# Gathering and normalising the first two groups of edge tiles during the setup of a graph network kernel

## What was changed

The first two groups (`EARLY` = 2, 27 tiles) are gathered from x itself, before the stores to `table0` are done, and are normalised in their ring places: VectorE takes their statistics and ScalarE applies them, as if they were two more chunks. Their indices are copied straight from TensorE's result and are not read back from `tile_src`. The gathers from `table0` begin at group 2, and only there GpSimd waits for the stores. Four of the six chunk buffers move behind the two groups in `ring`, the other two into `work`. TensorE's first product and the clearing on VectorE wait until all rows are normalised.

```diff
@@ -65,6 +65,9 @@
     CK = 7
     CHUNKS = -(-N // (P * CK))
     XB = 6
+
+
+    EARLY = 2
 
     def chunk_row(c):
         return min(c * P * CK, N - P * CK)
@@ -170,17 +173,14 @@
         fill_back = in_acc(P, i32)
         fill_zero = in_acc(P, i32)
 
-        halves6 = [in_acc(CK * 6).rearrange("p (j c) -> p j c", c=6) for k in range(2)]
-        mean2 = [in_acc(CK) for k in range(2)]
-        apart = [in_acc(CK) for k in range(2)]
-        squares = [in_acc(CK) for k in range(2)]
-        rstd = [in_acc(CK).rearrange("p (j o) -> p j o", o=1)[:, :, 0] for k in range(2)]
-        shift = [in_acc(CK).rearrange("p (j o) -> p j o", o=1)[:, :, 0] for k in range(2)]
+        halves6 = [in_acc(TG * 6).rearrange("p (j c) -> p j c", c=6) for k in range(2)]
+        mean2 = [in_acc(TG) for k in range(2)]
+        apart = [in_acc(TG) for k in range(2)]
+        squares = [in_acc(TG) for k in range(2)]
+        rstd = [in_acc(TG) for k in range(2)]
+        shift = [in_acc(TG) for k in range(2)]
         ACC_USED = at[0]
         assert ACC_USED <= BLOCKS * ACW
-
-        xbuf = [ring[:, c * CK * D:(c + 1) * CK * D].rearrange("p (j c) -> p j c", j=CK) for c in range(XB)]
-        assert XB * CK * D <= PLACES * RW
 
         ident = sb("ident", [P, P])
         iota = sb("iota", [P, P])
@@ -209,6 +209,26 @@
 
 
         work = sb("work", [P, 5136])
+
+        X_RING = EARLY * TG * RW
+        xflat = [ring[:, X_RING + c * CK * D:X_RING + (c + 1) * CK * D] for c in range(4)] + \
+                [work[:, c * CK * D:(c + 1) * CK * D] for c in range(XB - 4)]
+        xbuf = [t.rearrange("p (j c) -> p j c", j=CK) for t in xflat]
+        assert X_RING + 4 * CK * D <= PLACES * RW and 2 * CK * D <= 5136
+
+        def rows_in(c):
+
+            return CK if c < CHUNKS else TG - FRONT if c == CHUNKS else TG
+
+        def rows_ahead_of(c):
+            return sum(rows_in(i) for i in range(c))
+
+        def row_of(c, j):
+            if c < CHUNKS:
+                return xbuf[c % XB][:, j, :]
+            at = ((c - CHUNKS) * TG + TG - rows_in(c) + j) * RW
+            return ring[:, at:at + D]
+
         wat = [0]
 
         def in_work(width):
@@ -408,18 +428,19 @@
                             .then_inc(s_wload, 16)
 
             def deviations(c):
+                n = rows_in(c)
                 if c >= 2:
-                    act.wait_ge(s_h, CK * (c - 1))
+                    act.wait_ge(s_h, rows_ahead_of(c - 1))
                 act.wait_ge(s_st, c + 1)
-                nc.scalar.activation(rstd[c % 2][:, :], squares[c % 2], ACT.Ln, bias=eps[:, 0:1], scale=1.0 / D)\
+                nc.scalar.activation(rstd[c % 2][:, 0:n], squares[c % 2][:, 0:n], ACT.Ln, bias=eps[:, 0:1], scale=1.0 / D)\
                     .then_inc(s_ln, 1)
                 act.wait_ge(s_ln, c + 1)
-                nc.scalar.activation(rstd[c % 2][:, :], rstd[c % 2][:, :], ACT.Exp, scale=-0.5).then_inc(s_dev, 1)
+                nc.scalar.activation(rstd[c % 2][:, 0:n], rstd[c % 2][:, 0:n], ACT.Exp, scale=-0.5).then_inc(s_dev, 1)
 
             def normal(c):
                 act.wait_ge(s_sh, c + 1)
-                for j in range(CK):
-                    nc.scalar.activation(xbuf[c % XB][:, j, :], xbuf[c % XB][:, j, :], ACT.Relu,
+                for j in range(rows_in(c)):
+                    nc.scalar.activation(row_of(c, j), row_of(c, j), ACT.Relu,
                                          bias=shift[c % 2][:, j:j + 1], scale=rstd[c % 2][:, j:j + 1])\
                         .then_inc(s_h, 1)
 
@@ -438,6 +459,9 @@
                     normal(c - 1)
                 if c == 6:
                     columns()
+            for c in range(CHUNKS, CHUNKS + EARLY):
+                deviations(c)
+                normal(c)
 
         def pe_setup(pe):
 
@@ -530,26 +554,34 @@
                 return cols[0:NB, i:i + n]
 
             def statistics(c):
-                dve.wait_ge(s_xl[c % XB], (c // XB + 1) * 16)
-                h6 = halves6[c % 2]
-                for j in range(CK):
-                    if c and j == 3:
+                n = rows_in(c)
+                if c < CHUNKS:
+                    dve.wait_ge(s_xl[c % XB], (c // XB + 1) * 16)
+                else:
+                    for h in range(2):
+                        dve.wait_ge(s_rows0[h], landed(h, c - CHUNKS + 1))
+                    dve.wait_ge(s_mark0, (c - CHUNKS) * 32 + 16)
+                h6 = halves6[c % 2][:, 0:n, :]
+                apart_c, mean2_c, squares_c = apart[c % 2][:, 0:n], mean2[c % 2][:, 0:n], squares[c % 2][:, 0:n]
+                for j in range(n):
+                    if 0 < c < CHUNKS and j == 3:
                         shifts_of(c - 1)
-                    norm.mark(nc.vector.bn_stats(h6[:, j, :], xbuf[c % XB][:, j, :]))
+                    norm.mark(nc.vector.bn_stats(h6[:, j, :], row_of(c, j)))
 
                 norm.wait()
-                norm.mark(nc.vector.tensor_tensor(apart[c % 2], h6[:, :, 1], h6[:, :, 4], ALU.subtract))
-                norm.mark(nc.vector.tensor_tensor(mean2[c % 2], h6[:, :, 1], h6[:, :, 4], ALU.add))
-                norm.mark(nc.vector.tensor_tensor(squares[c % 2], h6[:, :, 2], h6[:, :, 5], ALU.add))
+                norm.mark(nc.vector.tensor_tensor(apart_c, h6[:, :, 1], h6[:, :, 4], ALU.subtract))
+                norm.mark(nc.vector.tensor_tensor(mean2_c, h6[:, :, 1], h6[:, :, 4], ALU.add))
+                norm.mark(nc.vector.tensor_tensor(squares_c, h6[:, :, 2], h6[:, :, 5], ALU.add))
                 norm.wait()
-                norm.step(nc.vector.scalar_tensor_tensor(apart[c % 2], apart[c % 2], D / 4.0, apart[c % 2], ALU.mult, ALU.mult))
-                nc.vector.tensor_tensor(squares[c % 2], squares[c % 2], apart[c % 2], ALU.add).then_inc(s_st, 1)
+                norm.step(nc.vector.scalar_tensor_tensor(apart_c, apart_c, D / 4.0, apart_c, ALU.mult, ALU.mult))
+                nc.vector.tensor_tensor(squares_c, squares_c, apart_c, ALU.add).then_inc(s_st, 1)
 
             def shifts_of(c):
+                n = rows_in(c)
                 if c >= 2:
-                    dve.wait_ge(s_h, CK * (c - 1))
+                    dve.wait_ge(s_h, rows_ahead_of(c - 1))
                 dve.wait_ge(s_dev, c + 1)
-                nc.vector.scalar_tensor_tensor(shift[c % 2][:, :], mean2[c % 2], -0.5, rstd[c % 2][:, :],
+                nc.vector.scalar_tensor_tensor(shift[c % 2][:, 0:n], mean2[c % 2][:, 0:n], -0.5, rstd[c % 2][:, 0:n],
                                                ALU.mult, ALU.mult).then_inc(s_sh, 1)
 
             def chunk(c):
@@ -712,7 +744,15 @@
             def sender_columns():
                 for n, (c, m) in enumerate(QUADS):
                     dve.wait_ge(s_from_pe, FROM_PE["senders"] + n)
+                    if n == 0:
+                        early_indices()
                     nc.vector.tensor_copy(t_idx_i[:, c * P:(c + m) * P], psum[3 + n % 4][:, 0:m * P]).then_inc(s_idx, 1)
+
+            def early_indices():
+                for k in range(EARLY):
+                    first = FRONT if k == 0 else 0
+                    at = k * TG + first - FRONT
+                    nc.vector.tensor_copy(idx_st[k][:, first:TG], psum[3][:, at:at + TG - first]).then_inc(s_idx0[k], 16)
 
             def receivers():
                 dve.wait_ge(s_vdst, VC * 16)
@@ -785,11 +825,15 @@
             bias_products()
             offsets()
             shifts_of(CHUNKS - 1)
+            statistics(CHUNKS)
             receivers()
+            shifts_of(CHUNKS)
             layer_weights()
             receiver_columns()
             run_links()
+            statistics(CHUNKS + 1)
             run_tables()
+            shifts_of(CHUNKS + 1)
             penalties()
             D_STEPS.append(own.count)
 
@@ -876,11 +920,12 @@
 
             return g * ((HG - 1) * 16) - (16 * (FRONT - 1) if h == 0 else 0)
 
-        def tile_gathers(pool, table, width, s_idx, s_rows, s_mark, s_done):
-
-            def gather(k, i, signal):
+        def tile_gathers(pool, table, width, s_idx, s_rows, s_mark, s_done, early=0):
+
+
+            def gather(k, i, signal, source=table):
                 at = (k * TG + i) * RW
-                pool.indirect_dma_start(ring[:, at:at + width], None, table,
+                pool.indirect_dma_start(ring[:, at:at + width], None, source,
                                         bass.IndirectOffsetOnAxis(idx_st[k][:, i:i + 1], 0)).then_inc(signal, 16)
 
             def all_ahead(g, h):
@@ -905,12 +950,14 @@
                         gather(k, i, s_rows[h])
 
             for k in range(SLOTS):
+                if early and k == early:
+                    stored_first(pool)
                 pool.wait_ge(s_idx[k], 16)
                 for h in range(2):
                     for i in range(FRONT if k == 0 and h == 0 else 0, HG):
                         if i == MARK and k + h > 0:
                             all_ahead(k, h)
```

(13 more changed lines are left out.)

## What the kernel has to compute

```python
h = jnp.maximum(_layernorm(x, axis=-1), 0.0)
x = x + _L0_gnn_ref(h, src, dst, W_left, b_left, W_right)
h = jnp.maximum(_layernorm(x, axis=-1), 0.0)
x = x + _L1_gnn_ref(h, edge_index, W, b, mag_w, mag_b, attn_w)

def _L0_gnn_ref(nodes, senders, receivers, W_left, b_left, W_right):
    seg_sum = jax.ops.segment_sum(nodes[senders], receivers, num_segments=num_nodes)
    counts = jax.ops.segment_sum(jnp.ones_like(receivers), receivers, num_segments=num_nodes)
    h_neigh = seg_sum / jnp.maximum(counts, 1.0)[:, None]
    out = jnp.concatenate((nodes, h_neigh), axis=1) @ W_left + b_left
    return out + nodes @ W_right
```

## Baseline

| what | value |
|---|---|
| time, median of 3 runs | 4260.11 us (4259.63 to 4260.22) |
| profiled execution, its own time | 4262.47 us |
| its span | 4260.4 us |
| GpSimd (POOL) busy | 3102.1 us, 73% |
| TensorE (PE) busy | 2941.3 us, 69% |
| VectorE (DVE) busy | 2650.8 us, 62% |
| ScalarE (ACT) busy | 1792.6 us, 42% |
| gathers, both stages (L883, POOL) | 3126, 2969.3 us busy, mean 950 ns; 1053.3 us idle before them, of which 897.8 us is "issue" |

### Profiler output for the unedited kernel

One profiled execution on the slowest core, in us unless ns is written; L12 is line 12 of the kernel. 1 busy time (PEld: TensorE's weight loads), 2 busy tenths in 40 slices (PEclk: granted clock), 3 DMA queues, 4 the chain that ended last, 5 costly groups with the idle time before them and its releaser, 6 DMA issues. The chain is left out here.

```text
span 4260.4 us, 81232 instructions
## 1 busy us (share of the span) xinstructions
PE 2941.3 (69%) x9815; PEld 1899.0 (45%) x9815; DVE 2650.8 (62%) x9258; ACT 1792.6 (42%) x5295; POOL 3102.1 (73%) x3264
## 2 busy tenths in 40 slices
PE   1477777777776777676747777777777677767760
PEld 1245555555554445454524444444444444444430
DVE  6666666666665666565536666565665555655576
ACT  4122222222121221111237666666766566656576
POOL 3677777777777777777477777777777777777775
PEclk8697888888887888788868777877877777877775
DMA  7454444445444444444344444444444444444457
GB/s 268 146 143 138 139 140 137 140 140 143 137 136 136 137 142 137 137 137 136 101 107 111 110 110 111 110 110 110 110 111 110 109 110 110 110 109 110 109 167 246
DMA packets 344756, 560.24 MB, mean 132 GB/s; under 512 B 156601, under 2 KB 238208, under 8 KB 342652
## 3 DMA queue, kind: packets, MB, share of 16 engines
q0 software_dynamic: 154080, 413.45, 35.8%
q10 hardware_dynamic: 76938, 79.31, 5.6%
q1 hardware_dynamic: 113330, 63.54, 5.4%
HBM read 487.37 MB, written 70.25 MB: 131 GB/s over the span
## 5 line engine op out<-in xcount | busy, mean ns | idle before, releaser
L883 POOL DMA_INDIRECT ring<-table,idx_st x3126 | 2969.3, 950 | 1053.3 <-issue 897.8
L1239 DVE TENSOR_TENSOR acc<-acc,bank 128x257 f32 x1660 | 699.8, 422 | 583.0 <-PE bank L1152 484.8
L1701 DVE SCALAR_TENSOR_TENSOR acc<-acc,fcol,bank 128x257 f32 x1660 | 795.2, 479 | 251.3 <-PE bank L1483 136.2
L1152 PE MATMUL bank<-ring,onehot 128*128 x1760 | 640.8, 482 | 417.4 <-DMA ring<-table,idx_st 239.2
L1483 PE MATMUL bank<-ring,extra 128*128 x1656 | 650.3, 513 | 30.3 <-DVE acc L1701 18.7
L1483 PE MATMUL bank<-ring,onehot 128*128 x1664 | 639.8, 508 | 43.7 <-ACT onehot L1547 30.5
L1540 ACT ACTIVATE work<-iota,loc_st 128x128 f32<-128x128 f32 x1660 | 634.0, 387 | 28.6 <-issue 13.9
L1152 PEld LDWEIGHTS bank<-ring,onehot 128*128 128x128 f32 x1760 | 357.9, 229 | 608.6 <-issue 579.7
L1152 PE MATMUL bank<-ring,extra 128*128 x1560 | 525.2, 443 | 106.3 <-DVE onehot L1247 71.5
L1547 ACT ACTIVATE onehot<-work,wcol,nwcol 128x128 f32<-128x128 f32 x832 | 401.0, 482 | 136.9 <-DVE acc L1701 129.4
L1483 PEld LDWEIGHTS bank<-ring,extra 128*128 128x128 f32 x1656 | 359.0, 245 | 191.4 <-issue 138.7
(11 more groups left out here) (287 smaller groups left out, 2936.6 us busy)
## 6 DMA issues: line engine op xcount, KB each, us to landing
ring<-table,idx_st POOLq DMA_INDIRECT x3126
own_rows<-work ACTq DMA_DIRECT2D x196, 128.0 KB
ring<-own_rows SPq DMA_DIRECT2D x8, 2048.0 KB, 8.3
table<-work ACTq DMA_DIRECT2D x98, 129.0 KB
ring<-in_x SPq DMA_DIRECT2D x14, 896.0 KB, 7.8
table<-ring ACTq DMA_DIRECT2D x14, 896.0 KB, 4.9
work<-table ACTq DMA_DIRECT2D x97, 128.0 KB
work<-in_x ACTq DMA_DIRECT2D x97, 128.0 KB
```

The costliest lines, as they stand in the source:

```text
L883: pool.indirect_dma_start(ring[:, at:at + width], None, table, bass.IndirectOffsetOnAxis(idx_st[k][:, i:i + 1], 0)).then_inc(signal, 16)
L1152: nc.tensor.matmul(psum[VB[(k + i) % VIS]][:, 0:ACW], hot_of(k, i), ring[:, bass.ds(at, ACW)], start=True, stop=True).then_inc(s_prod0, 1)
L1239: nc.vector.tensor_tensor(at, at, psum[VB[(k + i) % VIS]][:, 0:ACW], ALU.add).then_inc(s_acc0, 1)
L1701: nc.vector.scalar_tensor_tensor(at, at, fcol[u][:, i:i + 1], psum[VB[(k + i) % VIS]][:, 0:ACW], ALU.mult, ALU.add).then_inc(s_acc1, 1)
```

## A guess before measuring

First stage bound by GpSimd's gathers; VectorE's 12.5 us and loads' 7 us put TensorE near 179, some 4 us later group 4 begins at 183 to 185 instead of 200, saving 16 us: 4244 us, range 4230 to 4257.

## Timing with the edit

Change in run time: -0.43%.

| | before | after |
|---|---|---|
| time, median of 4 | 4259.87 us (4256.78 to 4260.22) | 4239.88 us (4236.06 to 4242.63) |
| ratio, 95% interval | | 0.9957 (0.9945 to 0.9968) |
| profiled execution: its own time, its span | 4262.47 us, 4260.4 us | 4237.72 us, 4236.0 us |

A forecast was written before the change was run, and what follows sets the result against it.

The forecast's parts named there:

- The bound: First gather stage: GpSimd issues a gather every 1.25 us without a break, so the stage's end moves with the gathers.
- The main cause of the gain: Start of the first gather stage: 27 gathers go into GpSimd's idle time, 27 x 1.25 = 33.9 us.
- group 4 could issue near 160 us: First gather of group 4, before at 200.23 us: possible near 160, but held to 183 to 185 by TensorE's later start.
- The added steps of VectorE: VectorE ahead of the penalties: 27 more row statistics at 0.36 us and some small steps, about 12.5 us.
- The later load: Last chunk loads: they slip because early gathers move 3.5 MB while transfer engines are 90% busy, estimated about 7 us.
- TensorE's products before the first free half: TensorE's start, near 179 us: it frees the first half of group 0 some 4 us later.
- The gathers' small rows: Early gathers, in the slower case: they slow chunk loads and stores and land late, so group 1's statistics hold VectorE.
- The way to the other side: Slower case: group 1's statistics hold VectorE, TensorE starts beyond 200 us, about 4272 us; chance of slower 0.04.

## Afterwards

### Why the prediction was right

**The bound.** The prediction said that the first gather stage runs at GpSimd's pace and that its end moves with the first gathers. That is shown: the kernel before, with TensorE's start moved 10.3 us earlier by clearing most of the accumulator during a store, took 4258.06 us, ratio 1.000 (0.9991 to 1.001). And in all five kernels that were profiled, with group 4 beginning anywhere from 170.76 to 200.23 us, the second stage began 1933.3 to 1935.9 us behind it.

**The main cause of the gain.** 27 gathers now issue from 71.42 us on, in GpSimd's idle time before the table is stored. The gathers of group 4, the first to reuse ring places, begin at 179.73 instead of 200.23 us; from there the pace is as before, and the 20.5 us arrive at the end as 20.0 us between the medians (4259.87 and 4239.88).

**Why it is not more.** The prediction said that group 4 could issue near 160 us but would wait for TensorE. It waited 12.07 us. Without this wait it would have begun near 168 us and not 160: the last store ended 3.45 us later, two gathers of group 2 took 2.36 and 2.75 us, and a wait of 1.77 us stood in group 3. Clearing most of the accumulator during the store let TensorE start at 167.05 instead of 176.02 us; the wait fell to 2.32 us, group 4 began at 170.76 us, and the kernel took 4230.63 us. So TensorE's start is what limits the change, and not the load on the transfer engines, which was no lower (100% against 98% busy from 80 to 100 us, and the table's last store let the gathers go on at 123.62 against 123.28 us). Gathering only one group early took 4241.06 us: its group 4 starts at 183.56 us behind a row of gathers without a wait for TensorE. With one group GpSimd is the limit, with two it is TensorE, and the second group's 16 gathers, worth 20 us of issue, move group 4 by 3.8 us; between the two medians it is 1.2 us, which single executions don't tell apart.

**The terms.** Two came out smaller in the change's own trace. The added steps of VectorE were put at 12.5 us and took 11.1: 9.0 for 27 rows of statistics (3.69 and 5.32) and the rest for small steps and waits for ScalarE. The later load was put at 7 us and measured 4.78 at the last chunk's load, 3.45 at the last store. A second pair of traces, of the kernel before and the changed one with the clearing cut up in both, has 12.9 us for the first term and 2.1 for the second (the last load's statistics from 106.23 against 104.12 us). So 12.5 us lies within what executions differ by, and the term that was too large is the later load, an estimate with no row behind its size, which measured 2 to 5 us. Together the two terms make 15.9 us in one pair and 15.1 in the other, where the prediction had 19.5. With 19.5 it put group 4 at 183 to 185 us, where it began at 179.73; hence 4244 for 4239.88 us. TensorE's products before the first free half were put at 4 us and took 3.7 (176.02 to 179.73).

**The transfer engines.** They rose from 90% to 98% busy between 80 and 100 us. The stores of normalised chunks, issued by ScalarE, took a median of 6.6 instead of 4.9 us to land (6.8 and 7.6 in the two other kernels with early gathers, 5.0 in the other one without), and the loads, issued by SyncE, wait for the store that empties their buffer: the last was issued at 98.0 instead of 93.8 us. The Trainium skill (Trainium Kernel Development and Optimization, Key Constraints) says that transfers issued from different engines' queues run on the same 16 engines and interleave; the trace agrees, with the stores that take 6.6 instead of 4.9 us when GpSimd's gathers run among them. The gathers' small rows did not hold VectorE: the statistics of group 1 ran from 126.60 us, all its gathers having been issued by 108.03 us, and no wait for them ended just before.

**The way to the other side** that the prediction named, TensorE starting beyond 200 us at a cost of 4272 us, did not come near: TensorE started at 176.02 us. Its price also does not follow from the prediction's own sum: a start at 200 us would put group 4 at 204 us, 4 us later than before, and 12 us take a start near 208. And even for no gain at all group 4 would have had to start 20.5 us later than it did.

### What to carry to other kernels

When work is moved into an idle stretch ahead of a stage, ask which buffers the stage fills and what first empties them: the gain ends where the consumer's start becomes the limit, here after little more than one of two groups. What the move adds to the engine on the consumer's starting path is paid in full there, even where that engine is far from busy on average. Before moving more, shorten that path: work that waits for a store can be cut so that only the part that touches the stored memory waits, which was worth nothing before the change and 9 us after it.

### What was not expected of the hardware

The rows of a large clearing on VectorE show idle time ahead of it that nothing ends ("issue"), and this time goes with its size. It is 4.62 us before a recorded 18.75 us for 22434 elements, and 1.34 us before 5.61 us for 6656; idle and recorded time together give 1.04 ns for an element in both. So the idle time is best read as part of the clearing, whose record begins late; the cut into pieces did not save it (1.34, 2.40 and 0.65 us before its rows), and the prediction, which took 18.75 us from the row, was not harmed since the start of TensorE was read directly. The Trainium skill (VectorE: DVE Perf Modes, section "Zero memsets can be issued as uint32 (trn2)") says that a memset takes one cycle for an element, and gives VectorE 0.96 GHz (Trainium Kernel Development and Optimization, NeuronCore Architecture); by that an estimate for the 22632 elements of the changed kernel is 23.6 us. The trace agrees when idle and record are taken together (4.67 + 18.92 = 23.59 us), and not with the record alone.

The pace of the gathers is not quite fixed: their mean was 950 ns in the profiled execution before and 948 ns in the one after, which alone is about 3 us in one stage. The median of the kernel before was 4259.87 us beside the changed kernel and 4257.94 us beside the experiments (single executions there from 4248.66 to 4262.24 us), so differences of 2 us in total time say nothing here, where rows of the timeline still do.
